# Block turns and lane shuffles on VectorE in place of TensorE's transposes and group means, in a four-layer kernel

## The chip, the cores and the metric

The kernel runs on one core of a Trainium2 chip. The metric is the device time of one execution in microseconds, the median of several runs. The engines are TensorE (PE, with PEld for its weight loads), VectorE (DVE), ScalarE (ACT), GpSimd (POOL) and SyncE (SP, which here only issues transfers). Each works through its own queue in the order written, and waits on semaphores for the others.

## The reference

Eight images of 16x16 positions and 128 channels go through four layers, all in float32. `L0` is an attention over a pooled image, with a residual. `L1` normalises over 32 groups of 4 channels, then attends with one head of 128, with a residual. `L2` normalises over 16 groups of 8 channels, then attends with 8 heads of 16, with a residual. `L3` transforms each image along its width (16) and its channels (128), applies a small two-layer network to each position and its mirror image, shrinks, transforms back, and adds its input.

```
xg = x.reshape(B, H, W, g, C // g)                        # L1: 32 groups, L2: 16 groups
xn = (xg - mean(xg)) * rsqrt(var(xg) + EPS)               # mean and var over H, W and the group
scores = softmax(q @ k.T * hd ** -0.5); o = scores @ v    # L2: per head
x = o @ w_out + b_out + x
y = einsum('vw,bhwd->bhvd', cas(W), einsum('bhwc,cd->bhwd', x, cas(C)))      # L3's transform
```

## The kernel before, in words

Everything stays in SBUF. An image is one tile `x0T(i)`, channels on the 128 partitions, 256 positions along the row; the residual stream is updated in place in it. The eight images are interleaved by four lists written out in the code, one for each of TensorE, ScalarE, VectorE and GpSimd, and a short one for SyncE: each entry is a function for one step of one image, and further arguments name semaphore values that must be reached before a PSUM bank is written again (`freed`, `after`). No planner runs at build time; the order of the lists is the order of the queues. Tiles of one image are in rings of three slots.

The steps that the change touches:

- **Group norms** (layers 1 and 2). `moments` (L1083) takes mean and variance of each channel, `mean` (L1088) brings them into one pair, GpSimd's `mean_square` (L383) adds the squared mean, TensorE's `gm1` and `gm2` (L525, L592) average over the channels of a group with a 128x128 matrix and a product of two columns, VectorE's `variance` and `variance_eps` (L1095, L1101) form the variance, GpSimd's `inverse_deviation` (L327) raises it to -0.5, and `normalised` (L1110) applies both, reading the mean from PSUM.
- **L2's scores and values.** `sm` (L626) forms scores for the row maximum, which VectorE takes in `nmax2_out` (L1148), 128x1024 at a time, four times per image. `nt` (L636) turns the maxima, SyncE spreads them into the operands, `st` (L647) forms the transposed scores with the maximum taken off, ScalarE's `exp2` (L907) exponentiates them, and `pv` (L658) multiplies by the values and by a column of ones, which gives each head's sum.
- **L2's division.** ScalarE copies the two halves of `pv` out (`oc`, L913), TensorE transposes them (`ot`, L669, four transposes) so that positions are on the partitions, VectorE takes the reciprocal of the sums and multiplies (`oinv_out` L1155, `on_out` L1161), TensorE transposes back (`ont`, L677, two), ScalarE copies (`onc`, L919), and `o2` (L685) multiplies by the output weights.
- **The residual of L2.** GpSimd adds the bias to the residual (`x2b_out`, L319), TensorE transposes that too (`x2t`, L583, two) into the bank that `ont` uses, and `x3_out` (L1168) adds it. From here to the end `x3(i)` has positions on the partitions.
- **L3.** `zm` (L699) transforms along the width, two products of 136 columns, the 17th column of a row repeating the first. ScalarE copies it out with channels on the partitions (`zc`, L924), GpSimd repeats the first row (`wrap`, L333) and forms sum and difference with the mirror image (`z_sum`, `z_difference`), `am` (L708, L710) applies the first layer, ScalarE and VectorE shape it (`odd_out`, `a_out`, `o1k_out`, `o1n_out`), `ym` (L720, L721) is the second layer, `yh` and `yn` (L1185) shrink, `v3` (L728) and `om` (L737) transform back, `xo` (L1193) adds the residual, and SyncE stores the image.

Of the kernel before, what the change touches and what calls it, by code (L numbers as in the profile page):

```python
# [7 lines left out]
F32 = mybir.dt.float32  # L8
# [18 lines left out]
GROUP1, GROUP2 = C // 32, C // 16  # L27
# [4 lines left out]
           "L2_conv_gn_scale", "L2_conv_gn_bias", "L2_conv_b_out", "odd_rows", "in_half0", "in_half1", "eps1", "eps2", "b1_0", "b1_1", "b2_0", "b2_1")  # L32
# [16 lines left out]
def table(t):  # L49
# [28 lines left out]
    at("cas_we")[:] = np.kron(np.eye(tile_h), np.concatenate([cas(W), cas(W)[:, :1]], axis=1))  # L78
# [17 lines left out]
    order = [SETS * j + g for g in range(SETS) for j in range(QUADS)]  # L96
    at("w2_q")[:] = heads[:, :, 0].reshape(C, C)
    at("w2_k")[:] = heads[:, :, 1].reshape(C, C)
    at("w2_v")[:] = heads[:, order, 2].reshape(C, C)
    at("w2_o")[:] = t["L2_conv_w_out"].reshape(HEADS, HD, C)[order].reshape(C, C)  # L100
# [17 lines left out]
    columns["eps1"], columns["eps2"] = np.full(P, EPS1, np.float32), np.full(P, EPS2, np.float32)  # L118
# [7 lines left out]
def build(nc, xT, xT_rest, weights, out):  # L126


    with ExitStack() as ctx:
# [38 lines left out]
        x0T_all, x2b_all = sb("x0T", [P, IMAGES, TOK]), sb("x2b", [P, IMAGES, TOK])  # L168

        def x0T(i):  # L170
# [14 lines left out]
        bn = [ring(f"bn{k}", [P, 6]) for k in (1, 2)]  # L185
        mv = [ring(f"mv{k}", [P, 2]) for k in (1, 2)]
        nvar, vare, rstd = ([ring(f"{n}{k}", [P, 1]) for k in (1, 2)]
                                      for n in ("nvar", "vare", "rstd"))
# [10 lines left out]
        def x2b(i):  # L199
            return x2b_all[:, i]  # L200


# [5 lines left out]
        oT = [ring(f"oT{g}", [P, TOK]) for g in range(SETS)]  # L208
        oinv = ring("oinv", [P, TILES, HEADS])
        on = ring("on", [P, TILES, HEADS, HD])  # L210

        onT = ring("onT", [P, 2 * TOK])
        x3 = ring("x3", [P, TILES, C], IMAGES)
# [21 lines left out]
            qk1 q1 v1_ps v1 e1 s1 nmax1 nb1 p1 p1n p1T_ps p1T o1 inv1 x2 x2T x2b  # L235
            bn1 mv1 ms1 gm1 nvar1 vare1 rstd1 xn1 bn2 mv2 ms2 gm2 nvar2 vare2 rstd2 xn2
            qk2 qkE qkO v2 vaug smaxE smaxO nmaxE nmaxO nmaxT stage rowsE0 rowsE1 rowsE2 rowsO0 rowsO1 rowsO2 sTE sTO expE expO
            pvE pvO oTE oTO oTT oinv on onT_ps onT o2 x3
            z_ps z zE zsum zdif a odd aneg o1k o1n y_ps yhigh yneg v3_ps s3 out_ps xout stored"""
# [16 lines left out]
        def _(sp):  # L256
# [15 lines left out]
            def store(i):  # L272
                sp.wait_ge(s["xout"], i + 1)
                sp.dma_start(out[:, i], x3(i)).then_inc(s["stored"], 16)
# [9 lines left out]
            spread(0, 1); spread(0, 0); spread(1, 0); spread(1, 1); spread(2, 1); spread(2, 0); spread(3, 0)  # L284
            spread(3, 1); spread(4, 1); spread(4, 0); spread(5, 1); spread(5, 0); spread(6, 0); spread(6, 1)
# [5 lines left out]
        def _(pool):  # L291
# [36 lines left out]

            def wrap(i, *marks):

                after(marks)
                pool.wait_ge(s["z"], i + 1)
                gp.tensor_copy(zE(i)[:, H, :], zE(i)[:, 0, :]).then_inc(s["zE"], 1)  # L333
# [45 lines left out]
            def mean_square(i, layer, *marks):  # L379
                after(marks)  # L380
                pool.wait_ge(s[f"mv{layer}"], i + 1)
                m = mv[layer - 1](i)
                gp.tensor_scalar(m[:, 1:2], m[:, 0:1], m[:, 0:1], m[:, 1:2], ALU.mult, ALU.add).then_inc(s[f"ms{layer}"], 1)  # L383

# [9 lines left out]

            fill(); pg_out(0); pg_out(1); phi_out(0); phi_out(1); pg_out(2); phi_out(2); pg_out(3, ("gw_ps", 1))
            phi_out(3); bias_wide(); scaled1(0); scaled1(1); scaled1(2); pg_out(4); scaled2(0); mean_square(0, 1)
            phi_out(4); mean_square(1, 1); inverse_deviation(0, 1); pg_out(5); phi_out(5); inverse_deviation(1, 1)
            mlp_sums(); mean_square(2, 1); pg_out(6); score_shift(0); phi_out(6); scaled2(1); inverse_deviation(2, 1)
            mean_square(3, 1); score_shift(1); scaled2(2); inverse_deviation(3, 1); mean_square(0, 2); score_shift(2)
            inverse_deviation(0, 2); mean_square(4, 1); pg_out(7); mean_square(1, 2); inverse_deviation(4, 1)  # L400
            phi_out(7); x2b_out(0); inverse_deviation(1, 2); score_shift(3); mean_square(2, 2)
            inverse_deviation(2, 2); score_shift(4); mean_square(5, 1); inverse_deviation(5, 1); mean_square(3, 2)
            mean_square(6, 1); inverse_deviation(3, 2); score_shift(5); inverse_deviation(6, 1); x2b_out(1)
            mean_square(4, 2); score_shift(6); inverse_deviation(4, 2); mean_square(7, 1); inverse_deviation(7, 1)
            x2b_out(2); wrap(0); z_difference(0); z_sum(0); score_shift(7); mean_square(5, 2)
            inverse_deviation(5, 2); x2b_out(3); mean_square(6, 2); wrap(1); z_sum(1); z_difference(1)
            inverse_deviation(6, 2); mean_square(7, 2); x2b_out(4); inverse_deviation(7, 2); x2b_out(5); x2b_out(6)
            wrap(2); z_difference(2); z_sum(2); wrap(3); z_difference(3); wrap(4); z_sum(3); x2b_out(7); z_sum(4)
            z_difference(4); wrap(5); z_sum(5); wrap(6); z_difference(5); z_difference(6); z_sum(6); wrap(7)
            z_difference(7, ("a", 6)); z_sum(7)  # L410

        @block.tensor
        def _(pe):
# [152 lines left out]
            def o1(i, b, *marks):  # L566
# [680 lines left out]
```

## Time and profile before

| What | Value |
|---|---|
| Median of 3 runs | 154.07 us (153.34 to 155.71) |
| The profiled execution | 154.05 us |
| Its span in the profile | 152.3 us |
| TensorE busy | 146.1 us (96%), 1405 instructions |
| VectorE busy | 104.0 us (68%), 265 instructions |
| ScalarE busy | 109.1 us (72%), 261 instructions |
| GpSimd busy | 51.7 us (34%), 115 instructions |
| Moved by DMA | 4.30 MB |

Busy time is the union of an engine's instructions; the span is from the first to the last instruction. A matrix product in float32 is recorded as two instructions, a transpose as one. TensorE's instructions overlap, so the time that one adds to the queue is shorter than its length: the chain of waits and the distance between starts show it.

### The profile page before, as it was taken

What the parts mean: (1) busy time and instruction counts of PE and PEld (TensorE: products, weight loads), DVE (VectorE), ACT (ScalarE), POOL (GpSimd) and SP (SyncE); (2) the same over time, 40 slices, a digit from 0 to 9 for tenths busy, and PEclk for the clock granted to TensorE, in tenths of its full rate; (3) what the DMA queues carried; (4) which work ended last, traced back from release to release, by engine and by line L of the source; (5) the groups of instructions that cost most, each with busy time, mean ns of one, the idle gap of its engine ahead of it and who ended that gap; (6) DMA issues with size and microseconds to landing.
All of it is one profiled execution on the core that took longest, in us unless ns stands there. A gap on an engine that the chain in (4) does not pass through costs nothing.

```text
span 152.3 us, 3718 instructions
## 1 busy us (share of the span) xinstructions
PE 146.1 (96%) x1405; PEld 114.5 (75%) x1405; DVE 104.0 (68%) x265; ACT 109.1 (72%) x261; POOL 51.7 (34%) x115
## 2 busy tenths in 40 slices
PE   7989999999999999999999999999999999999992
PEld 4679989877778679767766668767677657799991
DVE  0569999999996797648996279549876213255643
ACT  3589889764779756984688854796278896768870
POOL 6566984673344411622231031350200000725100
PEclk9999999999999999999999999999999999999999
DMA  5960000000000000000000000000000010000013
GB/s 148 336 273 4 9 0 0 0 2 4 2 2 4 0 2 6 0 0 2 6 4 4 4 0 0 9 0 4 4 0 4 8 40 0 34 4 34 0 37 136
DMA packets 2800, 4.30 MB, mean 28 GB/s; under 512 B 352, under 2 KB 2272, under 8 KB 2784
## 3 DMA queue, kind: packets, MB, share of 16 engines
q1 hardware_dynamic: 2496, 3.87, 7.3%
q8 instruction: 11, 0.18, 0.5%
q10 hardware_dynamic: 288, 0.21, 0.4%
q14 instruction: 5, 0.04, 0.1%
HBM read 2.90 MB, written 1.05 MB: 26 GB/s over the span
## 4 chain that ended last, share of the span: by engine, by line
PE 87%; DMA 4%; DVE 2%; ACT 2%; SPq 1%; issue 1%; POOL 1%; DVEq 0%
PE psum L647 11%; PE psum L658 10%; PE psum L626 9%; PE psum L553 5%; PE psum L573 5%; DMA tab<-in_weights 4%; PE psum L602 3%; PE psum L699 3%; PE psum L544 3%; PE psum L518 2%; PE psum L685 2%; PE psum L728 2%; PE psum L535 2%; PE psum L563 2%; PE psum L669 2%; PE psum L720 2%
## 5 line engine op out<-in xcount | busy, mean ns | idle before, releaser
L1148 DVE TENSOR_REDUCE nmax<-psum 128x4 f32<-128x1024 f32 x32 | 38.1, 1215 | 8.9 <-PE psum L626 8.8
L907 ACT ACTIVATE pT<-psum 128x1024 f32<-128x1024 f32 x32 | 31.4, 1026 | 3.6 <-PE psum L647 3.5
L647 PE MATMUL psum<-qk 32*128 32x256 f32 (+1 forms) x256 | 18.3, 400 | 0.1
L626 PE MATMUL psum<-qk 16*128 16x256 f32 (+1 forms) x256 | 18.1, 396 | 0.3 <-issue 0.3
L658 PE MATMUL psum<-pT,vaug_all 128*32 128x256 f32 x256 | 15.7, 382 | 0.0
L383 POOL TENSOR_SCALAR mv<-mv 128x1 f32<-128x1 f32 x16 | 6.2, 386 | 27.2 <-DVE mv L1088 27.0
L327 POOL TENSOR_TENSOR rstd<-vare,half 128x1 f32<-128x1 f32 x16 | 10.8, 678 | 12.3 <-DVE vare L1101 12.3
L626 PEld LDWEIGHTS psum<-qk 16*128 16x128 f32 (+1 forms) x256 | 11.8, 184 | 4.2 <-ACT pT L907 1.0
L647 PEld LDWEIGHTS psum<-qk 32*128 32x128 f32 (+1 forms) x256 | 11.6, 184 | 4.4 <-issue 1.5
L333 POOL COPY zE<-zE 128x17 f32<-128x17 f32 x8 | 1.6, 200 | 38.4 <-ACT zE L924 38.4
L658 PEld LDWEIGHTS psum<-pT,vaug_all 128*32 128x32 f32 x256 | 7.4, 109 | 6.2 <-issue 1.7
L913 ACT COPY oT<-psum 128x256 f32<-128x256 f32 x16 | 5.8, 379 | 6.5 <-PE psum L658 6.5
L867 ACT ACTIVATE p<-psum,nb 128x256 f32<-128x256 f32 x16 | 7.5, 475 | 2.5 <-POOL nb L392 2.5
L1110 DVE TENSOR_SCALAR xn<-x0T,psum,rstd 128x256 f32<-128x256 f32 x16 | 7.4, 460 | 2.5 <-POOL rstd L327 2.5
L1168 DVE TENSOR_TENSOR x<-psum,onT 128x256 f32<-128x256 f32 x8 | 3.4, 420 | 7.9 <-PE psum L685 7.8
L1185 DVE SCALAR_TENSOR_TENSOR yneg<-psum,c_high,yhigh 128x256 f32<-128x256 f32 x8 | 3.8, 482 | 6.9 <-ACT yhigh L952 6.8
L553 PE MATMUL psum<-xn,t1T 128*128 128x256 f32 x32 | 8.4, 385 | 0.0
L392 POOL TENSOR_SCALAR nb<-nmax,e 128x1 f32<-128x1 f32 x16 | 6.2, 396 | 6.5 <-DVE nmax L1118 6.5
L573 PE MATMUL psum<-p1T,v_all 128*128 128x256 f32 x32 | 8.3, 382 | 0.0
L823 ACT ACTIVATE theta_all<-psum,tab 32x128 f32<-32x128 f32 x16 | 5.8, 362 | 2.4 <-DVE pooled L1046 2.1
L319 POOL TENSOR_SCALAR x2b<-x0T,b_out 128x256 f32<-128x256 f32 x8 | 7.5, 942 | 0.0
L1083 DVE BATCH_NORM_STATS2 bn<-x0T 128x6 f32<-128x256 f32 x16 | 6.7, 421 | 0.2
(160 smaller groups left out, 353.9 us busy)
## 6 DMA issues: line engine op xcount, KB each, us to landing
out<-x SPq DMA_DIRECT2D x8, 128.0 KB, 1.9
tab<-in_weights SPq DMA_DIRECT2D x1, 708.0 KB, 8.6
tab<-in_weights SPq DMA_DIRECT2D x1, 576.0 KB, 6.2
x0T<-in_xT SPq DMA_DIRECT2D x4, 128.0 KB, 3.1
x0T<-in_xT_rest SPq DMA_DIRECT2D x1, 512.0 KB, 7.0
tab<-in_weights SPq DMA_DIRECT2D x1, 320.0 KB, 7.4
qk<-stage_all SPq DMA_DIRECT2D x16, 8.0 KB
tab<-in_weights ACTq DMA_DIRECT2D x1, 128.0 KB, 2.9
```

The source lines that it names most:

```text
L319: gp.tensor_scalar(x2b(i), x0T(i), b_out2[:, :], None, ALU.add).then_inc(s["x2b"], 1)
L327: gp.tensor_tensor(rstd[k](i), vare[k](i), half[:, :], ALU.pow).then_inc(s[f"rstd{layer}"], 1)
L553: last = mm(bank[b][:, u * TOK:(u + 1) * TOK], t1T(i)[:, u * P:(u + 1) * P], xn[0](i), start=True, stop=True)
L573: last = mm(bank[b][:, 0:TOK], v1_all[:, i % SLOTS, m, :], p1T(i)[:, m, :], start=(m == 0), stop=(m == TILES - 1))
L626: last = mm(bank[(b0, b1)[j // 2] + j % 2][:, u * TOK:(u + 1) * TOK], at[:, u, 0, :], at[:, :, 1, :], start=True, stop=True)
L647: last = mm(bank[(b0, b1)[j // 2] + j % 2][:, m * TOK:(m + 1) * TOK], at[:, m, 1, :], at[:, :, 0, :], start=True, stop=True)
L658: last = mm(bank[b][32 * j:32 * j + 32, 0:TOK], vaug_all[:, i % SLOTS, m, QUADS * g + j, :], pT[g](i)[:, j, m, :], start=(m == 0), stop=(m ...
L867: last = go(p1(i)[:, u, :], bank[home["s1", i]][:, u * TOK:(u + 1) * TOK], ACT.Exp, bias=nb1(i)[:, u:u + 1], accum_out=sum1(i)[:, u:u + 1])
L907: go(pT[g](i)[:, 2 * k:2 * k + 2].rearrange("p j m t -> p j (m t)"), pair(home["st", g, i][k]), ACT.Exp).then_inc(s["exp" + "EO"[g]], 1)
L1083: v.bn_stats(bn[layer - 1](i), x0T(i)).then_inc(s[f"bn{layer}"], 1)
L1110: v.tensor_scalar(xn[k](i), x0T(i), mean_of_group, rstd[k](i), ALU.subtract, ALU.mult).then_inc(s[f"xn{layer}"], 1)
L1148: v.tensor_reduce(nmax2(i)[:, g, 2 * k:2 * k + 2, :], pair(home["sm", g, i][k]).rearrange("p j (u m) -> p j u m", u=TILES), AX.X, ALU.max, ...
```

## The change

Four parts.

1. **Group norms.** The mean over a group's channels is formed on VectorE alone. A channel's statistics (6 numbers) are copied to its neighbour by a shuffle of the 32 lanes (`join`), doubling the row: 6 to 12 to 24, and to 48 for layer 2. The aggregate then combines 4 or 8 channels at once. `mean_square`, `gm1`, `gm2` and `variance` go; `normalised` reads the mean from SBUF; the matrices `mean1` and `mean2` leave the table.
2. **L2's division.** `pv` puts both sets of heads into one bank. VectorE turns it in blocks of 32x32 from PSUM (`turned`), divides, and turns it back (`back`). `oc`, `ot`, `ont` and `onc` go. `o2` becomes one product of 256 columns with channels on the partitions.
3. **The residual** stays by channel in `x0T(i)` to the end: `x3_out` adds product, bias and residual in one instruction, `x2b_out` and `x2t` go, `om` swaps its operands, the store reads `x0T(i)`.
4. **L3's first transform** takes the residual turned in blocks on VectorE (`zt`), is one product of 256 columns, and is turned back from PSUM on VectorE (`zc`, before on ScalarE). The 17th row and column are copied by GpSimd (`wrap0`, `wrap`).

All lists have a new order, and two pairs of SyncE's spreads change places.

```diff
-        bn = [ring(f"bn{k}", [P, 6]) for k in (1, 2)]
+        bn = [ring(f"bn{k}", [P, 6 * GROUPS_OF[k - 1]]) for k in (1, 2)]
...
+            def join(i, layer, n):
+                b = bn[layer - 1](i)
+                return v.stream_shuffle(b[:, 6 * n:12 * n], b[:, 0:6 * n], [r ^ n for r in range(32)])
+            def sh1(i, layer, *marks):
+                after(marks)
+                dve.wait_ge(s[f"bn{layer}"], i + 1)
+                join(i, layer, 1).then_inc(s[f"twos{layer}"], 1)
...
             def mean(i, layer, *marks):
+                dve.wait_ge(s["fours1" if layer == 1 else "eights2"], i + 1)
                 v.bn_aggr(mv[layer - 1](i), bn[layer - 1](i)).then_inc(s[f"mv{layer}"], 1)
-            def variance(i, layer, *marks):
...
+                v.tensor_scalar(vare[k](i), mv[k](i)[:, 1:2], (EPS1, EPS2)[k], None, ALU.add).then_inc(s[f"vare{layer}"], 1)
...
-                v.tensor_scalar(xn[k](i), x0T(i), mean_of_group, rstd[k](i), ALU.subtract, ALU.mult
+                v.tensor_scalar(xn[k](i), x0T(i), mv[k](i)[:, 0:1], rstd[k](i), ALU.subtract, ALU.mult
...
-                        last = mm(bank[b][32 * j:32 * j + 32, 0:TOK], vaug_all[:, i % SLOTS, m, QUADS * g + j, :],
+                        last = mm(bank[b][32 * j:32 * j + 32, g * TOK:(g + 1) * TOK], vaug_all[:, i % SLOTS, m, SETS * j + g, :],
...
+            def turned(i, *marks):
+                after(marks)
+                dve.wait_ge(s["pvE"], i + 1)
+                dve.wait_ge(s["pvO"], i + 1)
+                v.transpose(oB(i).rearrange("p g b r -> p (g b r)"), bank[home["pv", i]][:, :]).then_inc(s["oB"], 1)
...
+                v.reciprocal(oinv(i), oB(i)[:, :, :, HD]).then_inc(s["oinv"], 1)
...
+                v.tensor_tensor(on(i), oB(i)[:, :, :, 0:HD].rearrange("p g b d -> p b g d"),
+                                oinv(i).rearrange("p g b -> p b g").unsqueeze(3).to_broadcast((P, BLOCKS, SETS, HD)), ALU.mult
+                                ).then_inc(s["on"], 1)
+            def back(i, *marks):
+                after(marks)
+                dve.wait_ge(s["on"], i + 1)
+                v.transpose(onT(i), on(i).rearrange("p b g d -> p (b g d)")).then_inc(s["onT"], 1)
...
+                mm(bank[b][:, 0:TOK], w("w2_o"), onT(i), start=True, stop=True).then_inc(s["o2"], 1)
...
+                v.scalar_tensor_tensor(out=x0T(i), in0=bank[home["o2", i]][:, 0:TOK], scalar=b_out2[:, :], in1=x0T(i),
+                                       op0=ALU.add, op1=ALU.add).then_inc(s["x3"], 1)
+            def zt(i, *marks):
+                after(marks)
+                dve.wait_ge(s["x3"], i + 1)
+                v.transpose(xB(i), x0T(i)).then_inc(s["xB"], 1)
+            def zc(i, *marks):
+                after(marks)
+                dve.wait_ge(s["z_ps"], i + 1)
+                v.transpose(zE(i)[:, 0:H, 0:W], bank[home["zm", i]][:, 0:TOK].rearrange("p (h w) -> p h w", h=H)
+                            ).then_inc(s["z"], 1)
...
-                n = P // W * WE
-                for u in range(TILES):
-                    last = mm(bank[b][:, u * n:(u + 1) * n], x3(i)[:, u, :], w("cas_we"), start=True, stop=True)
+                pe.wait_ge(s["xB"], i + 1)
+                mm(bank[b][:, 0:TOK], w("cas_w")[:, 0:P], xB(i), start=True, stop=True).then_inc(s["z_ps"], 1)
...
+            def wrap0(i, *marks):
+                after(marks)
+                pool.wait_ge(s["z"], i + 1)
+                gp.tensor_copy(zE(i)[:, H, 0:W], zE(i)[:, 0, 0:W]).then_inc(s["zRow"], 1)
             def wrap(i, *marks):
+                pool.wait_ge(s["zRow"], i + 1)
+                gp.tensor_copy(zE(i)[:, :, W], zE(i)[:, :, 0]).then_inc(s["zE"], 1)
...
+            keep_clock(11, 0); proj0(0, 0); proj0(1, 1); proj0(2, 2); s0(0, 0); proj0(3, 3); gwm(0, 1, ("theta", 2))
+            s0(1, 4); gwm(1, 5); fold_biases(0, ("p0", 1)); s0(2, 2); p0t(0, 4, ("p0", 2)); proj0(4, 6); o0(0, 4)
...
+            st(6, 0, 2, 0, ("nmaxO", 16), ("expO", 11)); sm(7, 0, 4, 6, ("aneg", 3), ("expO", 12))
+            pv(5, 0, 2, ("expE", 13)); am(3, 3); st(6, 1, 0, 4, ("nmaxE", 15), ("expE", 14)); nt(7, 6); o2(4, 7)
+            ym(1, 3, ("aneg", 4)); pv(6, 0, 6, ("stage", 8)); pv(5, 1); pv(6, 1); st(7, 0, 0, 4); om(0, 2, ("oB", 6))
+            zm(4, 6, ("oB", 7)); o2(5, 7); st(7, 1, 0, 2, ("expE", 15), ("xout", 1)); pv(7, 0, 7, ("x3", 6))
+            o2(6, 6); zm(5, 0, ("expO", 15)); v3(1, 1); pv(7, 1); zm(6, 0, ("z", 6)); am(4, 6); ym(2, 2)
+            am(5, 7, ("oB", 8)); o2(7, 3); ym(3, 4); om(1, 6, ("aneg", 5)); zm(7, 5); v3(2, 2); am(6, 3)
+            ym(4, 7, ("aneg", 6)); ym(5, 6, ("xout", 2)); am(7, 3, ("aneg", 7)); v3(3, 7, ("yneg", 5)); om(2, 2)
+            ym(6, 4); om(3, 5); ym(7, 6, ("yneg", 6)); v3(4, 7); v3(5, 5, ("xout", 4)); v3(6, 4); om(4, 7); v3(7, 6)
+            om(5, 5); om(6, 4); om(7, 6)
...
+            a_out(2); nmax2_out(7, 0, 0); nmax2_out(7, 0, 1); a_out(3); x3_out(4); zt(4); turned(5); oinv_out(5)
+            turned(6); on_out(5); back(5); yn(1); xo(0); oinv_out(6); x3_out(5); on_out(6); zt(5); zc(4); back(6)
+            x3_out(6); zt(6); zc(5); turned(7); oinv_out(7); on_out(7); back(7); a_out(4); zc(6); x3_out(7); zt(7)
+            yn(2); a_out(5); zc(7); yn(3); xo(1); a_out(6); yn(4); a_out(7); xo(2); yn(5); xo(3); yn(6)
+            yn(7, ("v3_ps", 5)); xo(4); xo(5); xo(6); xo(7)
```

## Rows read from the trace of the kernel before

**Rows 1.** The page's first part: busy us, share of the span, instructions of each engine.

```profile
PE 146.1 (96%) x1405; PEld 114.5 (75%) x1405; DVE 104.0 (68%) x265; ACT 109.1 (72%) x261; POOL 51.7 (34%) x115
```

**Rows 2.** The page's fourth part: the chain that ended last, shares by engine.

```profile
PE 87%; DMA 4%; DVE 2%; ACT 2%; SPq 1%; issue 1%; POOL 1%; DVEq 0%
```

**Rows 3.** Stretches: from:to, length, busy us (instructions) by engine, clock, DMA share, GB/s.

```profile
0.00:20.00 20.00, 18.00 (x111) 15.06 (x112) 12.92 (x52) 14.35 (x46) 14.00 (x38) 1.00 0.43 147
20.00:45.00 25.00, 24.93 (x188) 20.30 (x191) 24.64 (x77) 18.65 (x61) 12.88 (x27) 1.00 0.01 2
45.00:118.60 73.60, 72.46 (x807) 53.70 (x799) 54.26 (x106) 52.37 (x104) 18.55 (x36) 1.00 0.01 3
118.60:149.30 30.70, 30.68 (x313) 25.41 (x309) 11.68 (x34) 23.76 (x52) 6.30 (x16) 1.00 0.07 23
149.30:152.30 3.00, 0.02 (x1) 0.00 (x0) 0.53 (x2) 0.00 (x0) 0.00 (x0) 0.90 0.38 131
```

**Rows 4.** VectorE's waits, 45 to 118.6 us: us in total, times, longest.

```profile
DVE nmax L1148 <- PE psum L626: 8.8, 9, 2.1
```

**Rows 5.** The chain in order of time, 98 to 120 us: start, us it adds, what.

```profile
98.10 1.86 PE psum L658 x32
...
106.04 0.47 PE psum L699 x4
...
112.17 0.24 PE psum L710 x2
112.42 0.44 PE psum L669 x4
...
112.97 0.22 PE psum L583 x2
113.18 0.45 PE psum L728 x4
...
114.08 0.22 PE psum L677 x2
...
117.23 0.45 PE psum L685 x4
117.67 1.07 PE psum L647 x16
...
119.26 0.43 PE psum L720 x2
```

**Rows 6.** TensorE's instructions in order, 47.7 to 50 us: start, us.

```profile
47.77 0.28 PE L592 MATMUL psum<-mv,tab 128*128 128x2 f32 x2
47.91 0.69 PE L544 MATMUL psum<-wvo,xn 128*128 128x129 f32 x4
...
49.60 0.38 PE L525 MATMUL psum<-mv,tab 128*128 128x2 f32 x2
49.85 0.46 PE L553 MATMUL psum<-xn,t1T 128*128 128x256 f32 x1
```

**Rows 7.** VectorE's groups: out<-in, count | busy us, mean ns | idle before.

```profile
L1148 DVE TENSOR_REDUCE nmax<-psum 128x4 f32<-128x1024 f32 x32 | 38.1, 1215 | 8.9 <-PE psum L626 8.8
...
L1118 DVE TENSOR_REDUCE nmax<-psum 128x2 f32<-128x512 f32 x8 | 5.4, 681 | 1.1 <-PE psum L553 1.1
...
L1095 DVE TENSOR_SCALAR nvar<-psum 128x1 f32<-128x1 f32 x16 | 4.5, 282 | 2.0 <-PE psum L592 2.0
L1139 DVE SCALAR_TENSOR_TENSOR x0T<-psum,bo,x0T 128x256 f32<-128x256 f32 x8 | 3.8, 479 | 3.8 <-PE psum L573 3.7
...
L1168 DVE TENSOR_TENSOR x<-psum,onT 128x256 f32<-128x256 f32 x8 | 3.4, 420 | 7.9 <-PE psum L685 7.8
```

**Rows 8.** VectorE's instructions in order, 23.9 to 24.7 us: start, us.

```profile
24.12 0.15 DVE L1038 TENSOR_SCALAR c_low<-c_t 128x1 f32<-128x1 f32 x1
24.19 0.14 DVE L1039 TENSOR_SCALAR c_high<-c_t 128x1 f32<-128x1 f32 x1
```

More of the change, by code:

```diff
@@ L95, in table @@
     heads = t["L2_conv_w_qkv"].reshape(C, HEADS, 3, HD)
-    order = [SETS * j + g for g in range(SETS) for j in range(QUADS)]
     at("w2_q")[:] = heads[:, :, 0].reshape(C, C)
     at("w2_k")[:] = heads[:, :, 1].reshape(C, C)
-    at("w2_v")[:] = heads[:, order, 2].reshape(C, C)
-    at("w2_o")[:] = t["L2_conv_w_out"].reshape(HEADS, HD, C)[order].reshape(C, C)
+    at("w2_v")[:] = heads[:, :, 2].reshape(C, C)
+    at("w2_o")[:] = t["L2_conv_w_out"]
     for k in range(2):
@@ L207, in build @@
         pT = [ring(f"pT{g}", [P, QUADS, TILES, TOK], 2) for g in range(SETS)]
[L208 to L213, printed above, removed]
+        BLOCKS = TOK // 32
+        oB = ring("oB", [P, SETS, BLOCKS, 32])
+        oinv = ring("oinv", [P, SETS, BLOCKS])
+        on = ring("on", [P, BLOCKS, SETS, HD])
+        onT = ring("onT", [P, TOK])
+        xB = ring("xB", [P, TOK])
         zE = ring("zE", [P, HE, WE])
@@ L273, in store @@
                 sp.wait_ge(s["xout"], i + 1)
-                sp.dma_start(out[:, i], x3(i)).then_inc(s["stored"], 16)
+                sp.dma_start(out[:, i], x0T(i)).then_inc(s["stored"], 16)
             load_x(0)
@@ L377, in z_difference @@
                                 ).then_inc(s["zdif"], 1)
[L379 to L383, printed above, removed]
             def score_shift(i, *marks):
@@ L683, in o2 @@
                 pe.wait_ge(s["onT"], i + 1)
-                for u in range(TILES):
-                    last = mm(bank[b][:, u * C:(u + 1) * C], onT(i)[:, u * P:(u + 1) * P], w("w2_o"),
-                              start=True, stop=True)
-                last.then_inc(s["o2"], 1)
+                mm(bank[b][:, 0:TOK], w("w2_o"), onT(i), start=True, stop=True).then_inc(s["o2"], 1)
             def zm(i, b, *marks):
@@ new lines, in _ @@
+            x1_out(6); nmax2_out(1, 1, 1); mean(5, 1); inv1_out(4); variance_eps(5, 1); inv0_out(7); p1_scaled(4)
+            p0_scaled(7); normalised(5, 1); nmax2_out(1, 0, 0); nmax2_out(1, 0, 1); moments(3, 2); moments(6, 1)
+            sh1(3, 2); x1_out(7); sh1(6, 1); sh2(6, 1); mean(6, 1); x2_out(4); sh2(3, 2); moments(7, 1); sh3(3, 2)
+            nmax2_out(2, 1, 0); variance_eps(6, 1); moments(4, 2); nmax1_out(5); normalised(6, 1); nmax2_out(2, 1, 1)
+            sh1(7, 1); sh1(4, 2); sh2(7, 1); turned(0); mean(3, 2); mean(7, 1); oinv_out(0); sh2(4, 2)
@@ new lines, in _ @@
+            variance_eps(3, 2); on_out(0); sh3(4, 2); back(0); mean(4, 2); inv1_out(5); variance_eps(7, 1)
+            variance_eps(4, 2); normalised(3, 2); nmax1_out(6); p1_scaled(5); x3_out(0); normalised(7, 1); zt(0)
+            nmax2_out(2, 0, 0); nmax2_out(2, 0, 1); turned(1); normalised(4, 2); inv1_out(6); oinv_out(1)
+            nmax2_out(3, 0, 0); zc(0); on_out(1); p1_scaled(6); back(1); nmax2_out(3, 0, 1); x3_out(1); x2_out(5)
+            moments(5, 2); zt(1); nmax1_out(7); a_out(0); nmax2_out(3, 1, 0); nmax2_out(3, 1, 1); sh1(5, 2)
@@ new lines, in _ @@
+            x2_out(6); inv1_out(7); moments(6, 2); p1_scaled(7); sh1(6, 2); zc(1); sh2(5, 2); sh3(5, 2); mean(5, 2)
+            variance_eps(5, 2); yn(0); normalised(5, 2); sh2(6, 2); nmax2_out(4, 1, 0); nmax2_out(4, 1, 1); x2_out(7)
+            nmax2_out(4, 0, 0); sh3(6, 2); moments(7, 2); sh1(7, 2); sh2(7, 2); nmax2_out(4, 0, 1); mean(6, 2)
+            turned(2); sh3(7, 2); mean(7, 2); nmax2_out(5, 0, 0); variance_eps(6, 2); variance_eps(7, 2); oinv_out(2)
+            nmax2_out(5, 0, 1); a_out(1); turned(3); on_out(2); back(2); normalised(6, 2); nmax2_out(5, 1, 0)
```

341 lines of the change are left out of this document (119 added, 222 removed).

## The prediction, as it was put on record

> **What bounds the kernel now.** I read the page's busy times first: TensorE is busy 96% of the span, ScalarE 72%, VectorE 68% [rows 1]. As a modelled end can make TensorE look busier than it is, I next read the chain that ended last: 87% of it is TensorE's own instructions, 2% VectorE's [rows 2]. So TensorE's queue, in order, is the pace. The third view is the busy time by stretches, cut at 45 us and at 118.6 us, where VectorE finishes its last score maximum [rows 3]. There TensorE is full from 20 us on, at a granted clock of 1.00 (2.4 GHz) up to the last stretch. VectorE differs by stretch: 24.64 of 25.00 us from 20 to 45 us (98.6%), 54.26 of 73.60 from there to 118.6 us (73.7%), 11.68 of 30.70 after that. So two engines can be full together, and VectorE's room lies behind 45 us. Its longest wait between 45 and 118.6 us is for TensorE's scores, 8.8 us in 9 waits [rows 4].
>
> The profiled execution took 154.05 us, 1.75 us around a span of 152.3 us; the median of the three runs is 154.07 us, so the sum needs no shift.
>
> **What TensorE loses.** In the chain of waits an instruction has only the time that it adds to the queue. Per image the attention output's four transposes (L669) have 0.44 us, the residual's two (L583) 0.22 us, the normalised output's two (L677) 0.22 us [rows 5]. L3's first transform goes from 0.47 us (L699) to one product of 256 columns, and L2's output product from 0.45 us (L685) likewise; one such product has 0.43 us (L720) [rows 5]. That is 0.44 + 0.22 + 0.22 + 0.04 + 0.02 = 0.94 us, 7.5 us for eight images. The sixteen group-mean products of two columns add little although each shows 0.28 us or more: the next instruction starts 0.14 us after one of them and 0.25 us after another [rows 6]. Sixteen are 2.2 to 4.0 us; I take the middle, 3.1 us. In all 10.6 us (9.7 to 11.5).
>
> **What VectorE gains.** No block turn or shuffle stands in the trace, so I go by neighbours.
> - The turn of the attention output reads 128x512 from PSUM, like the maximum of L1118 (681 ns); it could be as dear as the 128x1024 maximum (1215 ns), hardly cheaper than L1118 [rows 7]. I take 681 ns, as the shape is the same: 8 x 0.681 = 5.4 us, at most 9.7.
> - Three more turns per image of 128x256 (back, the turned residual, the first transform turned back) are like the add of L1168, 420 ns [rows 7]; at most L1118's 681 ns, hardly less than 420. 24 x 0.42 = 10.1 us, at most 16.3.
> - Forty shuffles of 6 to 24 elements. Two neighbouring one-column instructions start 0.07 us apart though each lasts 0.14 to 0.15 us [rows 8]. A shuffle may be two instructions and wait for the one before, 0.30 us. I take 0.10 us, nearest to the spacing, since the order puts other work between most of them: 4.0 us (2.8 to 12).
> - The sixteen variance instructions go: 16 x 0.282 = 4.5 us [rows 7]. The residual add becomes the three-operand form, 479 for 420 ns, 0.5 us in all. Aggregating 24 or 48 numbers for 6 is 0.5 us at 1.04 ns an element, the slope between the two maxima [rows 7].
>
> The sum is +16.0 us (14.8 to 34.5): VectorE goes from 104.0 to 120.0 us.
>
> **What is costed at nothing.** ScalarE loses four copies per image and gains none; at 72% [rows 1] it was not the pace, and only its large exponentials stay exposed. GpSimd loses the mean squares and the residual with bias, and gets one copy more per image; at 34% [rows 1] it hides this, unless the first row's copy waits for a turn on VectorE with score shifts behind it in the queue. Loads shrink by the two mean matrices and the wide transform; they end early in the first stretch, and the same table still has to land before the folded biases, which now stand two products earlier in TensorE's queue. I take gain and loss there to cancel. The stores are as many and as large. The queues' new orders I cost through the model below.
>
> **The sum.** The kernel's end is T, the end of the last score maximum on VectorE, plus what TensorE still has to do. Now that is 30.70 us, then 3.00 us for the last adds and stores [rows 3]. In the new order these stand behind the last score product: 6 products with the values at 0.93 us (half of the 1.86), 3 of the transposed scores at 1.07, 4 + 4 single products at 0.43, 5 L3 sum/difference pairs at 0.48, 7 second layers at 0.86, 15 last transforms at 0.45 [rows 5], and a small transpose: 27.5 us. The last two maxima, 2.3 us, run beside the first of them, so 25.2 us remain after T. VectorE has 20.3 us to do in that stretch by the prices above, so TensorE sets it. The time is T + 25.2 + 3.0 + 1.75 = T + 29.95.
>
> If TensorE alone sets T, it moves from 118.6 by what leaves its queue ahead of T, 10.6 - (30.7 - 25.2) = 5.1 us, to 113.5, and the time is 143.45, the whole 10.6 us gained. But VectorE has 120.0 - 20.3 = 99.7 us to do before T. It did 12.92 + 24.64 = 37.6 us by 45 us, and those stretches are full or wait for loads and first products, so I leave them as they are. Then 62.1 us lie between 45 us and T, and T = 45 + 62.1/f, where f is how full VectorE gets. TensorE sets the pace only if f is over 62.1/68.5 = 0.907. Now f is 0.737, because TensorE is late; between 20 and 45 us it was 0.986. I take the middle, 0.861: T = 117.1, and the time is **147.0 us**, 7 us gained of 10.6. What is late next is VectorE.
>
> **The rivals.** About 2% is what a measurement of this kernel can tell from no change: under 151.0 is faster, over 157.2 slower. On the scale of f these are 0.817 and 0.755.
>
> - *The forecast: f between 0.817 and 0.907, or TensorE as the pace, 143.4 to 151.0.* For it: both engines full at once for 25 us [rows 3]. Chance 0.66.
> - *Better than the queue alone.* The group norm's chain loses two changes of engine and the attention output three, and the new orders may remove some of what VectorE and ScalarE still hold of the chain, 2% each or 6 us [rows 2]. A third of that is 2 us: 141.5. Against it: most of TensorE's stretches have no gap. Chance 0.08.
> - *No change: f between 0.755 and 0.817, or dearer instructions at my f.* Turns at their upper prices add 10.5 us, 4.5 of which fall behind T: 45 + 68.1/0.861 = 124.1, 154.0 us. Shuffles at 0.30 us add 8.0 us: T 126.4, 156.4 us. Against it: an element costs 1.04 ns in both large maxima, and a turn also reads each element once. Chance 0.17.
> - *Slower: VectorE's queue waits as it does now.* The turn, the division, the turn back, the residual, its turn and the transform's turn stand in one queue with the maxima, and each image goes through TensorE three times between them. While one waits for its product, the maxima behind it wait too, and these release the exponentials. If f stays 0.737, T = 45 + 84.3 = 129.3 and the time is 159.2 us. It decides once f is under 0.755. For it: 0.737 is the only fill that this stretch has shown. Against it: VectorE's waits there are for a TensorE that had no gap, so they were slack and not a lack of order. Chance 0.09.
>
> The Trainium skill ("VectorE: DVE Perf Modes", Rules for kernel authors) speaks against this change: it leaves a 128x128 transpose to TensorE where the result may lie in PSUM, and asks for few VectorE instructions, as each empties the pipe. By that rule the last rival, 159.2 us, is the likely one, since VectorE gets 56 instructions more (32 turns and 40 shuffles come, 16 go). The trace agrees that TensorE is the cheaper one (two transposes add 0.22 us to its queue [rows 5], a 128x256 instruction on VectorE has 0.42 us [rows 7]), but not that each small instruction pays its full length (0.07 us apart [rows 8]), and the rule doesn't ask which engine is full.
>
> **How the numbers follow.** Faster is 0.66 + 0.08 = 0.74, within 2% 0.17, slower 0.09. The range leaves out 0.05 below and 0.15 above: the better rival's far part below 142.5 us; above, the slower rival and those no-change cases in which f is under 0.79 (T = 123.6, 153.5 us). It takes in the lower bounds of the unknown prices, since TensorE's 143.45 us holds there, and the turns' upper bound nearly. So 142.5 to 153.5.
>
> **What would show it.** In the profile of the changed kernel: TensorE's busy time near 135 us, with none of the sixteen two-column products and only the transposes of the two softmaxes and of the maxima; VectorE near 120 us; a turn of 128x512 near 0.68 us, those of 128x256 near 0.42, a shuffle adding 0.10 us; the last score maximum ending near 117 us with VectorE some 86% full from 45 us on; TensorE full from there to the last product, some 25 us. I am wrong if shuffles or turns cost twice that, if the first 45 us grow because VectorE was full there already, if image 7's own steps after its exponentials, not TensorE's queue, set the last 25 us, or if GpSimd's wrap copies hold back the norms behind them.

## The result: 144.74 us, and the profile after

The changed kernel takes 144.74 us (median; 144.11 to 146.68) where the kernel before, timed beside it, takes 153.99 us. The ratio is 0.940 with a 95% interval of 0.934 to 0.946: faster by 9.25 us. The forecast was 147.0 us in a range of 142.5 to 153.5. Executions in which the granted clock fell take longer and are left out of the ratios (here the one of 146.68 us, in the repeat below one of 192.75 us); three at a mean clock of 0.988 did go into two ratios below, which therefore have a second figure without them. The profiled execution took 144.11 us, 1.81 us around a span of 142.3 us.

The page's first part and the shares of its fourth, as in [rows 1, 2]:

```profile
PE 137.0 (96%) x1277; PEld 102.2 (72%) x1277; DVE 117.3 (82%) x361; ACT 96.0 (67%) x229; POOL 39.3 (28%) x99
...
PE 93%; DVE 3%; ACT 1%; issue 1%; DVEq 0%
```

TensorE lost 9.1 us of busy time (137.0 for 146.1) and VectorE gained 13.3 (117.3 for 104.0). TensorE is still the pace: 93% of the chain is its own. VectorE's instructions went from 265 to 361: the 56 forecast and 40 short companions of the shuffles.

The stretches, cut where those of [rows 3] were cut: at 45 us, at the end of the last score maximum (here 113.03 us), and at TensorE's last product. The columns are those of [rows 3].

```profile
0.00:20.00 20.00, 18.90 (x111) 15.69 (x112) 13.86 (x70) 15.01 (x51) 13.54 (x37) 1.00 0.39 137
20.00:45.00 25.00, 24.89 (x198) 20.52 (x200) 24.30 (x97) 18.71 (x60) 7.80 (x18) 1.00 0.01 2
45.00:113.03 68.03, 66.89 (x741) 45.11 (x737) 60.73 (x149) 45.46 (x86) 12.83 (x30) 1.00 0.01 3
113.03:139.40 26.37, 26.36 (x244) 20.87 (x237) 17.89 (x48) 16.86 (x36) 5.16 (x16) 1.00 0.08 26
139.40:142.30 2.90, 0.00 (x0) 0.00 (x0) 0.50 (x2) 0.00 (x0) 0.00 (x0) 1.00 0.42 138
```

After range and length each engine has its busy time and count: TensorE, its weight loads, VectorE, ScalarE, GpSimd. Between 45 us and the last maximum VectorE is now 60.73 of 68.03 us busy, 89%, where it was 74% [rows 3]: the change's work lies there. The first 45 us did not grow: the first of the large score maxima starts at 32.46 us, before at 32.87. TensorE is 98% busy in the third stretch and full in the fourth. The whole gain lies in two places: the last maximum ends 5.6 us earlier (118.6 to 113.0), and TensorE has 4.3 us less to do behind it (30.70 to 26.37).

VectorE's new groups (columns as in [rows 7]):

```profile
L1076 DVE STREAM_TRANSPOSE oB<-psum 128x512 f32<-128x512 f32 x8 | 5.7, 708 | 3.4 <-PE psum L614 3.3
...
L1108 DVE STREAM_TRANSPOSE xB<-x0T 128x256 f32<-128x256 f32 x8 | 3.5, 440 | 0.2
L1094 DVE STREAM_TRANSPOSE onT<-on 128x256 f32<-128x256 f32 x8 | 3.5, 435 | 0.1
L1113 DVE STREAM_TRANSPOSE zE<-psum 128x256 f32<-128x256 f32 x8 | 3.5, 431 | 0.4 <-PE psum L633 0.4
...
L1016 DVE BATCH_NORM_AGGREGATE mv<-bn 128x2 f32<-128x48 f32 x8 | 2.8, 354 | 0.1
L995 DVE STREAM_SHUFFLE bn<-bn 128x12 f32<-128x12 f32 x16 | 2.6, 163 | 0.0
L995 DVE STREAM_SHUFFLE bn<-bn 128x6 f32<-128x6 f32 x16 | 2.4, 157 | 0.0
...
L1016 DVE BATCH_NORM_AGGREGATE mv<-bn 128x2 f32<-128x24 f32 x8 | 2.0, 246 | 0.0
...
L995 DVE STREAM_SHUFFLE bn<-bn 128x24 f32<-128x24 f32 x8 | 1.4, 177 | 0.0
...
L995 DVE LOAD_MASK_SELECT bn<-bn x40 | 0.5, 13 | 0.2
```

The turns take 708 ns and 431 to 440 ns, 3 to 5% more than the 681 and 420 taken. A shuffle lasts 157 to 177 ns, but what it adds to the queue is read from the starts. VectorE in order, start and length in us:

```profile
29.42 0.16 DVE L995 STREAM_SHUFFLE bn<-bn 128x6 f32<-128x6 f32 x1
29.50 0.42 DVE L983 TENSOR_TENSOR x0T<-psum,x0T 128x256 f32<-128x256 f32 x1
...
39.63 0.16 DVE L995 STREAM_SHUFFLE bn<-bn 128x12 f32<-128x12 f32 x1
...
39.83 0.18 DVE L995 STREAM_SHUFFLE bn<-bn 128x24 f32<-128x24 f32 x1
```

Behind 24 of the forty shuffles the next instruction starts 0.07 to 0.09 us later (29.42 to 29.50), where the order puts another image's work there. Behind eight it starts 0.20 to 0.21 us later, in seven of them because it belongs to the same norm and needs the shuffle (39.63 to 39.83). All forty together take 4.6 us of the queue from start to start, without waits for other engines.

### The profile page after: what moved, and what is told of

Same layout as the page of the kernel before. It is cut to its first block, busy times and chain, and to the rows that moved or that the text cites. A ratio compares the mean times of both kernels' runs of the same rounds, so it can differ in the third digit from the quotient of the medians.

```text
span 142.3 us, 3505 instructions
## 1 busy us (share of the span) xinstructions
PE 137.0 (96%) x1277; PEld 102.2 (72%) x1277; DVE 117.3 (82%) x361; ACT 96.0 (67%) x229; POOL 39.3 (28%) x99
## 4 chain that ended last, share of the span: by engine, by line
PE 93%; DVE 3%; ACT 1%; issue 1%; DVEq 0%
PE psum L599 12%; PE psum L614 11%; PE psum L578 11%; PE psum L544 5%; PE psum L524 5%; PE psum L465 4%; PE psum L497 3%; PE psum L515 3%; PE psum L562 3%; PE psum L633 3%; PE psum L534 3%; PE psum L506 3%; PE psum L661 3%; PE psum L554 2%; PE psum L653 2%; PE psum L654 2%
## 5 line engine op out<-in xcount | busy, mean ns | idle before, releaser
L599 PE MATMUL psum<-qk 32*128 32x256 f32 (+1 forms) x256 | 18.3, 400 | 0.3 <-issue 0.3
L309 POOL TENSOR_TENSOR rstd<-vare,half 128x1 f32<-128x1 f32 x16 | 9.5, 599 | 31.6 <-DVE vare L1022 31.6
L614 PE MATMUL psum<-pT,vaug_all 128*32 128x256 f32 x256 | 16.5, 384 | 0.3 <-ACT pT L834 0.3
L599 PEld LDWEIGHTS psum<-qk 32*128 32x128 f32 (+1 forms) x256 | 11.7, 184 | 5.7 <-DVE nmax L1067 1.7
L315 POOL COPY zE<-zE 128x16 f32<-128x16 f32 x8 | 1.7, 210 | 42.1 <-DVE zE L1113 42.1
L1076 DVE STREAM_TRANSPOSE oB<-psum 128x512 f32<-128x512 f32 x8 | 5.7, 708 | 3.4 <-PE psum L614 3.3
L815 ACT ACTIVATE qk<-psum,q_odd,tab 128x512 f32<-128x512 f32 x8 | 6.2, 778 | 2.6 <-PE psum L555 2.6
L1029 DVE TENSOR_SCALAR xn<-x0T,mv,rstd 128x256 f32<-128x256 f32 x16 | 6.7, 416 | 0.5 <-POOL rstd L309 0.5
L953 DVE TENSOR_REDUCE pooled<-psum 128x64 f32<-128x256 f32 x8 | 3.3, 418 | 4.4 <-PE psum L465 4.4
L840 ACT COPY odd<-psum 128x144 f32<-128x144 f32 x8 | 2.2, 277 | 6.9 <-PE psum L643 6.8
L524 PEld LDWEIGHTS psum<-xn,t1T 128*128 128x128 f32 x32 | 5.6, 190 | 1.3 <-issue 0.7
```

The costliest lines, as they stand in the source:

```text
L309: gp.tensor_tensor(rstd[k](i), vare[k](i), half[:, :], ALU.pow).then_inc(s[f"rstd{layer}"], 1)
L524: last = mm(bank[b][:, u * TOK:(u + 1) * TOK], t1T(i)[:, u * P:(u + 1) * P], xn[0](i), start=True, stop=True)
L599: last = mm(bank[(b0, b1)[j // 2] + j % 2][:, m * TOK:(m + 1) * TOK], at[:, m, 1, :], at[:, :, 0, :], start=True, stop=True)
L614: last = mm(bank[b][32 * j:32 * j + 32, g * TOK:(g + 1) * TOK], vaug_all[:, i % SLOTS, m, SETS * j + g, :], pT[g](i)[:, j, m, :], start=(m ...
L1029: v.tensor_scalar(xn[k](i), x0T(i), mv[k](i)[:, 0:1], rstd[k](i), ALU.subtract, ALU.mult).then_inc(s[f"xn{layer}"], 1)
```

## Which queue sets the time: experiments on the changed kernel

Two theories went in. In the forecast's (V in the expectations), VectorE's queue is the late one, TensorE would stand at 113.5 us, and only VectorE's fill (its busy share) between 45 us and the last maximum counts. In its rival (T there), TensorE's queue is the pace alone and VectorE's additions hide. A third (O) gives the gain to the shorter chains and the new orders; the next section is on the orders. Every time below is a median, and each difference is taken between ratios to the kernel before, which ran on the same chip (153.9 to 154.2 us).

**The changed kernel again**, unedited, as the zero for the others.

> The changed kernel once more, as the base for the runs beside it: 0.940 of the kernel before, about 144.7 us, by every theory.

Measured: 144.42 us, 0.936 [0.934, 0.939].

**More work on TensorE**: eight identity transposes ahead of each of L2's output products, into a bank that the product then overwrites.

```diff
                 pe.wait_ge(s["onT"], i + 1)
+                for _ in range(8):
+                    tr(bank[b][:, 0:P], ident, ident)
                 mm(bank[b][:, 0:TOK], w("w2_o"), onT(i), start=True, stop=True).then_inc(s["o2"], 1)
```

> The changed kernel with eight transposes of the identity put ahead of each image's L2 output product, 64 in all, whose results nothing reads: TensorE's queue gets back about the transposes that the change took out, 64 x 0.11 = 7.0 us. If TensorE's queue is the pace (theory T), the time grows by about 7.0 us, to some 152 us. If VectorE's fill sets the end of the last score maximum, as the prediction had it (theory V), only what stands behind that maximum counts, four images' 0.88 us, and the time grows by about 3.5 us, to 148 us. If the gain came from fewer hand-overs between engines and from the new orders (theory O), the time grows by 1 to 3 us, to 146 to 148 us.

Measured: 151.22 us, 0.981 [0.977, 0.984], so 6.8 us more than the changed kernel for 7.0 us of transposes at 0.11 us each [rows 5]. Stretches of this kernel, cut at its last maximum:

```profile
45.00:116.15 71.15, 70.10 (x770) 48.55 (x769) 61.04 (x149) 45.44 (x86) 12.83 (x30) 1.00 0.01 3
116.15:146.00 29.85, 29.84 (x277) 24.32 (x269) 17.92 (x49) 16.86 (x36) 5.18 (x16) 1.00 0.07 23
```

The last maximum moved by 3.1 us and the stretch behind it by 3.5, about half of the 64 transposes each. TensorE has no slack, also where VectorE was meant to be the late one.

**More work on VectorE**: an addition of 128x256 into a spare tile, behind the wait for the scores, sixteen in all.

```diff
                 dve.wait_ge(s["smax" + "EO"[g]], i + 1)
+                if k == 0:
+                    v.tensor_tensor(spare(i * SETS + g), x0T(i), x0T(i), ALU.add)
                 v.tensor_reduce(nmax2(i)[:, g, 2 * k:2 * k + 2, :],
```

> The changed kernel with one spare add of 128x256 on VectorE ahead of the first maximum of each set of heads, 16 in all, whose results nothing reads: 16 x 0.33 to 0.42 = 5.3 to 6.7 us more in VectorE's queue, all before the last maximum. Theory V: the last maximum comes later by 5.9/0.893 = 6.6 us, the time is about 151 us. Theory T: VectorE has 7.3 us of idle time between 45 us and the last maximum and can take most of it: under 2 us more, 145 to 147 us. Theory O: as T, or up to 3 us more.

Measured: 148.93 us, 0.965 [0.962, 0.968], 4.4 us more for 16 x 0.421 = 6.7 us of additions. The stretch of this kernel:

```profile
45.00:117.71 72.71, 68.96 (x749) 45.98 (x747) 65.59 (x167) 46.61 (x86) 13.19 (x30) 1.00 0.01 3
```

VectorE is 90.2% busy there, hardly fuller than the 89.3% without the additions, and TensorE fell from 98.3% to 94.8%: now TensorE waits. The time lies between what V (151 us) and T (under 147 us) expected.

**Half of these additions** (the same edit with `k == 0 and g == 0`, eight).

> The changed kernel with eight spare adds of 128x256 on VectorE, behind the wait for the even heads' scores only, 2.6 to 3.4 us in its queue. If each microsecond on VectorE costs its share from the first one (theory V), half of the 4.5 us: 2.2 us more, 146.7 us. If VectorE has some slack before it becomes the pace (theory T up to a knee), under 1 us more, 144.5 to 145.4 us.

Measured: 146.02 us, 0.949 [0.947, 0.951], 1.9 us more. That is about half of the 4.4, so no slack is used up first.

**The same sixteen additions ahead of the wait** for the scores, on columns of the table, so that they can fill VectorE's own wait.

```diff
                 after(marks)
+                if k == 0:
+                    wide = tab[:, AT["w0_o"][0]:AT["w0_o"][0] + TOK]
+                    v.tensor_tensor(spare(i * SETS + g), wide, wide, ALU.add)
                 dve.wait_ge(s["smax" + "EO"[g]], i + 1)
```

> The changed kernel with sixteen spare adds of 128x256 on VectorE, results unread, as in the run with 4.5 us more, but each stands ahead of the wait for the scores and not behind it, so that it can run while VectorE waits for TensorE (4.1 us of such waits in the changed kernel). If the load in VectorE's queue set the end (theory V), the time grows by the same 4.5 us, to about 149 us. If it was the delay between scores and maximum (theory L, latency: TensorE waits for each maximum before the transposed scores), the add that fits into a wait costs nothing: 1 to 2.5 us more, 145.5 to 147 us. If TensorE alone sets the pace (theory T), under 1 us.

Measured: 147.08 us, 0.958 [0.954, 0.962], 3.4 us more, or 2.8 by the four executions at a clock of 0.997 and above. So 1.0 to 1.6 us of the 4.4 hid in the waits for scores, and the time lies between the 4.5 us more of theory V and the 1 to 2.5 of theory L. The stretch of this kernel:

```profile
45.00:117.46 72.46, 70.18 (x765) 47.36 (x765) 67.39 (x172) 47.49 (x87) 13.94 (x31) 1.00 0.01 3
```

VectorE is 93.0% busy here, so the 90.2% with the additions behind the wait is no ceiling: how full it gets depends on where the work stands.

**Less work on VectorE**: the shuffles left out, each channel normalised by itself.

```diff
-                dve.wait_ge(s["fours1" if layer == 1 else "eights2"], i + 1)
-                v.bn_aggr(mv[layer - 1](i), bn[layer - 1](i)).then_inc(s[f"mv{layer}"], 1)
+                dve.wait_ge(s[f"bn{layer}"], i + 1)
+                v.bn_aggr(mv[layer - 1](i), bn[layer - 1](i)[:, 0:6]).then_inc(s[f"mv{layer}"], 1)
```

> The changed kernel without the shuffles: each channel is normalised by its own mean and variance, not its group's. VectorE loses 40 shuffles at about 0.08 us and the longer aggregates (4.8 for 2.8 us), 5.2 us in all, and TensorE nothing. Theory V: the last maximum comes earlier by 5.2/0.893 = 5.8 us, until TensorE holds it: the time falls to between 139 and 142 us. Theory T: 0 to 1 us less, 143.7 to 144.7 us. Theory O: each norm's chain is 0.4 to 0.6 us shorter, 1 to 2 us less, about 143 us.

Measured: 145.69 us, 0.942 [0.938, 0.946]: no gain, where VectorE's queue is 6.6 us shorter (4.6 us of shuffles, and 2.0 us of the aggregates; the expectation took 5.2). By itself VectorE is not the bound.

**Less work on TensorE**: half of L1's value products left out, 3.5 us, all ahead of the last maximum.

```diff
                 pe.wait_ge(s["p1T"], i + 1)
-                for m in range(TILES):
+                for m in range(1):
```

> The changed kernel with half of layer 1's products with the values left out (the second half of the keys): TensorE loses 8 x 0.43 = 3.5 us, all before the last score maximum, the other engines nothing. Theory T (TensorE's queue alone is the pace): 141 us. Theory B (both queues are near their limit, so that more on either costs and less on one alone gives little): 143.5 to 144.5 us.

Measured: 143.56 us, 0.932 [0.928, 0.937], 0.6 us less for 3.5. The stretch of this kernel:

```profile
45.00:111.74 66.74, 64.94 (x716) 42.89 (x718) 59.73 (x147) 44.53 (x83) 11.91 (x29) 1.00 0.01 3
```

VectorE keeps its fill, 89.5% (59.73 of 66.74). TensorE's gaps ahead of the last maximum grow from 2.3 to 3.9 us, its products for the transposed scores (L599) wait 0.6 us for VectorE's maxima, where they had not waited, and their weight loads 2.7 us for 1.7. So TensorE by itself is not the bound ahead of the last maximum either. Both theories fall in their pure form. Adding to TensorE costs nearly all of what is added and adding to VectorE 40 to 65% of it; taking from one alone gives nearly nothing. That the two queues hold each other there is the reading that fits all six runs. Taking from both at once, which would show it, was not run.

## What the parts are worth: prices and orders

**The group-mean products put back** in the changed kernel, as sixteen products of two columns ahead of each layer's first product on the normalised tile, their result unused.

```diff
                 pe.wait_ge(s["xn1"], i + 1)
+                mm(bank[b][:, 0:2], ident, xn[0](i)[:, 0:2], start=True, stop=True)
                 mm(bank[b][:, 0:TOK], w1qk[:, :], xn[0](i), start=True, stop=True).then_inc(s["qk1"], 1)
```

> The changed kernel with sixteen products of two columns on TensorE, one ahead of each first product of layers 1 and 2, results unread: the group-mean products that the change took out, without their waits. By the distances between starts in the old trace 16 x 0.14 to 0.25 = 2.2 to 4.0 us: 146.6 to 148.4 us if TensorE's queue is the pace (theory T). If they fit between other products, as two columns hardly load the array: under 1 us, about 145 us.

Measured: 147.64 us, 0.960 [0.956, 0.964], 3.7 us more, or 3.4 without the one execution at a clock of 0.988: 0.21 to 0.23 us for a product of two columns. The price of 3.1 us in bounds of 2.2 to 4.0 [rows 6] holds. With the 6.8 us of the transposes this is 10.2 to 10.5 us, put back one at a time, against a gain of 9.25.

**The shuffled norms alone in the kernel before**: `gm`, `mean_square` and `variance` go, the shuffles and the aggregate stand in a row where `mean` stood, and all else keeps its order.

```diff
-            x1_out(0); sum0_out(2); moments(0, 1); inv0_out(2); mean(0, 1); x1_out(1); p0_scaled(2); moments(1, 1)
+            x1_out(0); sum0_out(2); moments(0, 1); inv0_out(2); sh1(0, 1); sh2(0, 1); mean(0, 1); x1_out(1); p0_scaled(2); moments(1, 1)
...
-            proj0(5, 1, ("gw", 2)); o0(1, 4); fold_values(2, ("p0", 3)); gm1(0); proj0(6, 3, ("theta", 5))
+            proj0(5, 1, ("gw", 2)); o0(1, 4); fold_values(2, ("p0", 3)); proj0(6, 3, ("theta", 5))
```

> The kernel before, in its own order, with the first part of the change alone: shuffles and aggregates in place of the squared means, the group-mean products and the variances; three waits are added for the order that the products had given. Theory T: TensorE loses 2.2 to 4.0 us, so 150 to 152 us. Theory V: VectorE gains 40 x 0.08 + 2.0 - 4.5 + 0.4 = 1.1 us where it was full already (20 to 45 us), 154 to 155 us. Theory O: the norm's chain is about 1 us shorter in each of 16 places, but the old lists hold each step where it stood, so 152 to 154 us.

Measured: 158.22 us, 1.028 [1.025, 1.030]: slower by 4.2 us, though TensorE has sixteen products fewer, and outside what any of the theories expected. Its stretch from 20 to 45 us, and VectorE in order in it:

```profile
20.00:45.00 25.00, 23.04 (x160) 17.32 (x158) 23.91 (x101) 16.29 (x53) 10.19 (x22) 1.00 0.01 2
```

```profile
27.37 0.16 DVE L1064 STREAM_SHUFFLE bn<-bn 128x6 f32<-128x6 f32 x1
...
27.57 0.17 DVE L1064 STREAM_SHUFFLE bn<-bn 128x12 f32<-128x12 f32 x1
...
27.78 0.18 DVE L1064 STREAM_SHUFFLE bn<-bn 128x24 f32<-128x24 f32 x1
28.00 0.37 DVE L1085 BATCH_NORM_AGGREGATE mv<-bn 128x2 f32<-128x48 f32 x1
```

In a row each instruction waits for the one before, and they start 0.20 to 0.22 us apart instead of 0.07 to 0.09. Many of them fall where VectorE was already full [rows 3], and there TensorE gets gaps: 23.04 of 25.00 us busy, before 24.93. Its chain of waits from 20 to 46 us runs mostly through VectorE. The fourth large maximum ends 2.6 us later than before (42.0 us for 39.4), the last one, at 122.96 us, 4.3 us later: the rest is lost behind 45 us.

**The same with other images' steps between the shuffles**, and the aggregate where `variance` stood, the rest still in the old order. The cut of the edit is against the run before it, its lists wrapped anew.

```diff
-            inv0_out(2); sh1(0, 1); sh2(0, 1); mean(0, 1); x1_out(1); p0_scaled(2); moments(1, 1)
+            inv0_out(2); sh1(0, 1); x1_out(1); p0_scaled(2); sh2(0, 1); moments(1, 1)
...
-            sum0_out(3); sh1(1, 1); sh2(1, 1); mean(1, 1); variance_eps(0, 1)
+            sum0_out(3); sh1(1, 1); mean(0, 1); variance_eps(0, 1)
```

> The kernel before with the shuffled norms in its old order, as in the run of 158.2 us, but the two or three shuffles and the aggregate of a norm no longer stand in a row: other steps of the old list stand between them, the aggregate where the variance stood. Theory C (a shuffle that waits for the one just before it starts 0.20 us after it, one with other work between 0.07 to 0.08 us, and VectorE was full from 20 to 45 us): 40 x 0.12 = 4.8 us of VectorE's time come back, 153.5 to 155 us. Theory V (VectorE's load as such is too much for the old order): 156 to 158 us. Theory T (TensorE's queue is the pace): 150 to 152 us.

Measured: 155.13 us, 1.005 [1.003, 1.008]. Spreading takes back 3.4 of the 4.2 us. There is still no gain from the products that went.

**The opposite in the changed kernel**: each norm's shuffles put in a row right ahead of its aggregate (a cut, its lists wrapped anew).

```diff
-            inv0_out(2); pool0(5); moments(0, 1); p0_scaled(2); sh1(0, 1); nmax0_out(3); bias_sums2()
-            sh2(0, 1); x1_out(1); mean(0, 1); moments(1, 1)
+            inv0_out(2); pool0(5); moments(0, 1); p0_scaled(2); nmax0_out(3); bias_sums2()
+            x1_out(1); sh1(0, 1); sh2(0, 1); mean(0, 1); moments(1, 1)
```

> The changed kernel with the shuffles of a norm moved to stand right ahead of its aggregate, in a row; all else in its place. Theory C: VectorE loses up to 40 x 0.12 = 4.8 us, most of it where it is full, and the time grows by 3 to 4.8 us, to 147.5 to 149 us. Theory T: TensorE's queue hides it, under 1 us more.

Measured: 148.94 us, 0.965 [0.961, 0.969], 4.4 us more. All forty shuffles now take 0.19 to 0.22 us, 8.1 us from start to start, where they took 4.6: 3.5 us more, as eight of them had paid the long price already. The other 0.9 us is not accounted for. So almost half of the change's gain hangs on where the shuffles stand in the list.

**TensorE's relief alone in the old order**: in the kernel before, five of an image's eight transposes of division and residual left out, with the rest read from one part.

```diff
                 pe.wait_ge(s["oTO"], i + 1)
-                for u in range(TILES):
-                    for g in range(SETS):
+                for u in range(1):
+                    for g in range(1):
```

> The kernel before, order and all, with TensorE's queue made lighter: of the eight transposes per image for L2's division and residual only three remain, and what they would have written is read from the one part that is there or from what lay in the bank; the other engines do the same work. 40 transposes at 0.11 us, 4.4 us less. Theory T: 149.5 to 150.5 us. Theory O (the old order's waits close the gap): 153 to 154 us.

Measured: 152.29 us, 0.989 [0.986, 0.992]: 1.8 us of the 4.4 that the transposes add at 0.11 us each (3.8 by the starts in this trace, as a lone transpose sometimes adds more). So the old order turns less than half of a shorter TensorE queue into time.

## Why the prediction was right, and where its sum was off

- **What bounds the kernel.** It held: TensorE's queue was and is the pace [rows 2], and VectorE had room only behind 45 us [rows 3]. The work went there.
- **What TensorE loses, 10.6 us.** Its two prices were tested by putting work back: 6.8 us measured for 7.0 of transposes, 3.4 to 3.7 for the group means' 3.1. The busy time fell by 9.1 us and the span by 10.0.
- **VectorE's prices.** The turns held (708 and 431 to 440 ns). The shuffles came to 4.6 us for 4.0: 0.07 to 0.09 us each with independent work behind them, 0.20 to 0.21 ahead of an instruction that needs them, between the 0.10 taken and the 0.30 kept as an upper bound. The aggregates were mis-sized: 246 and 354 ns for 24 and 48 numbers are 4.5 ns a number, not 1.04; sixteen of them take 4.8 us where those of 6 numbers took 2.8, so 2.0 us more instead of 0.5. Offsets came from two sides. A turn does not add its whole length, as the next instruction starts before its end: by the starts the 32 turns add 14.5 us, not 15.5. And steps left out of the sum got shorter: `normalised` (L1029, sixteen times) has 416 ns instead of 460 now that it reads the mean from SBUF, `variance_eps` (L1022) 145 instead of 164. VectorE's work ahead of the last maximum, 13.86 + 24.30 + 60.73 = 98.9 us, is near the 99.7 worked out. In all it gained 13.3 us, not 16.0.
- **The step that missed: "I take the middle, 0.861"** for how full VectorE gets between 45 us and the last maximum. It got 60.73/68.03 = 0.893, and the maximum ended at 113.0 us instead of 117.1. Of these 4.1 us, 2.6 are the fill (45 + 62.1/0.893 = 114.5) and the rest is 1.4 us less work in that stretch. The middle of two fills stood for a property of an order that nobody had run. The branch in which TensorE alone sets the last maximum put it at 113.5, and that was the nearer one.
- **The remainder behind the maximum** was 26.37 us, 1.2 more than 25.2, and the tail 2.90 for 3.00. With 1.81 us around the span, 113.03 + 26.37 + 2.90 + 1.81 = 144.11. The two misses have opposite signs, and 2.9 us remain against 147.0.
- **"What is late next is VectorE"** is half right. Its fill of 0.893, the 0.902 with additions, and the threshold of 0.907 at which the sum hands the pace to TensorE lie together. But 0.930 with the additions ahead of the wait shows that no fixed fill bounds VectorE, and neither queue by itself sets the time ahead of the last maximum. Behind it TensorE does. VectorE's longest waits in that stretch are still for scores, at half the 8.8 us of [rows 4]:

```profile
DVE nmax L1067 <- PE psum L578: 4.1, 5, 1.5
```

- **The slower rival** (the queue waits as now, 159.2 us) did not come. The shuffled norms alone in the old order gave a time close to it, 158.22 us, but not mainly by its mechanism, an image's step that waits and holds the maxima behind it: from 20 to 46 us, where 2.6 of the 4.3 us are lost, VectorE waits only 0.3 us for other engines. What costs there is shuffles in a row in a full stretch, nearer to the dearer shuffles of the no-change rival and to the prediction's second way to be wrong. The prediction's sum costed the new orders through the fill alone. The runs show them to be a condition: in the old order the norms lose 4.2 us (0.8 spread), and the relief of TensorE gives 1.8 of 4.4.
- **The rule for few instructions.** Shuffles in a row start 0.20 to 0.22 us apart, shuffles with another image's work behind them 0.07 to 0.09. The Trainium skill ("VectorE: DVE Perf Modes", Rules for kernel authors) asks for a small count of chained VectorE instructions, as the pipe is drained after each. The trace agrees for instructions that wait for one another; behind a shuffle, work of another image starts before the shuffle's 157 to 177 ns are over. The prediction also held against the change that the Trainium skill, in the same table, leaves a transpose of 128x128 to TensorE. The turns here are in blocks of 32x32, and no run times them alone against the transposes that they replace, so this case does not decide on that row.

What stays open: what each of the four parts gives in the new order. The division, the residual and L3's transform were not tried one by one, since each moves tiles that the others' order depends on. What the new order gives without the new instructions was not run either. None of the other kernels that do all of the work beats the changed one.

## What to carry to other kernels

Work may move from a full engine to one with room, but look at the room by stretch, and give the moved work an order in which few small instructions wait for the one before: that alone was 4.4 us here. To see which queue is the bound, add to each and take from each, as either test alone would have named the wrong one here. Where taking from either gives nearly nothing, as in this kernel, the next saving to try is on both at once. An unknown fill is better bounded by the threshold at which the other engine takes over than by the middle of two old stretches.

## What the runs showed of the hardware

- A shuffle of VectorE's lanes comes with a mask load of 13 ns. It lasts 157 to 177 ns for 6 to 24 elements, and takes mostly 0.07 to 0.09 us of the queue ahead of independent work that waits for nothing else, but 0.19 to 0.22 ahead of an instruction that needs it.
- A float32 turn in 32x32 blocks lasts nearly as long as another instruction of its shape: 708 ns for 128x512 from PSUM (a maximum 677), and for 128x256 435 to 440 ns from SBUF and 431 from PSUM (an addition from PSUM 421).
- The aggregate of channel statistics grows by 4.5 ns a number (246 to 354 ns from 24 to 48), four times the slope of the large maxima [rows 7].
- A product of two columns in float32 takes 0.21 to 0.23 us of a full TensorE queue, as much as two 128x128 transposes (0.22 us [rows 5]).
